# A fused network kernel: token blocks kept resident, routing steps spread out, weight splits moved, the down product in fp32, and two shared tiles placed behind the routed blocks

## The chip, the cores and the metric

One core of one Trainium2 chip. The metric is the device time of one execution in microseconds (us). Engines in the text: TensorE (PE in rows, PEld for its weight loads), VectorE (DVE), ScalarE (ACT), GpSimd (POOL), and SyncE (SP), which here only issues DMAs.

## What is computed

Two layers over x of 4 batches x 256 tokens x 256 channels, with a context of the same tokens x 128 channels. Each layer adds a gated mixing step and a gated feed-forward step:

```python
x = x + tanh(g_xattn[0]) * selective_scan(ctx, layernorm(x), ...)
x = x + tanh(g_ffn[0])   * bitlinear_ffn(layernorm(x), w1, w2)
x = x + tanh(g_xattn[1]) * cross_attention(layernorm(x), ctx, ...)   # 16 heads of 128
x = x + tanh(g_ffn[1])   * moe_ffn(layernorm(x), ...)
```

The change is in the last one. With xm the normalised x (1024 tokens x 256):

```python
scores = softmax(xm @ gate_weight.T)                 # 8 experts
w, idx = top_k(scores, 2); w = w / sum(w)
routed = sum over the 2 picks of w * ((silu(xm @ w_gate[e].T) * (xm @ w_up[e].T)) @ w_down[e].T)  # inner size 176
shared = (silu(xm @ sw_gate.T) * (xm @ sw_up.T)) @ sw_down.T                                      # inner size 352
```

## The kernel before, in words

The program is one instruction stream for each engine, with semaphores between them. Up to the routed blocks the order of an engine's steps is planned by hand: `plan()` (L151) yields (time, step, index) with times counted in heads of attention, the table `AT` gives each step's time, `AFTER` adds an offset for each engine, and `in_order` (L203) sorts the steps of one engine by that. So a changed number in `AT` moves a step ahead of others or behind them in an engine's queue, and every later step of the queue waits behind it.

**Attention** runs 64 heads (4 batches x 16). A head `n` on TensorE is `scores` (L692), `probs_T` (four transposes, L704), `values` (L717) and `project_out` (L728), with one or two heads in flight between them; projections of later heads (`piece`, through L474) are mixed in up to head 57. VectorE takes the row maximum (`head_max`, L1462), the reciprocal (L1472) and copies the value product out of PSUM (L1478); ScalarE does the exponentials (L1057) and copies the transposed probabilities (L1065); GpSimd normalises them (L1752). The heads' scores may run two ahead of the exponentials, and there is one PSUM buffer for the value product.

**Routing** of a batch starts when its last head is done: `m_stat`, `m_xn` (normalise), `m_T`, `m_route` (logits), `m_pick` (top 2), `m_mask` (L1528: one compare for each of 2 token tiles x 2 picks, counts so far), `m_rank` (ranks by matmul), `m_pos` (L1545: place of each token in the slot table), `m_scatter` (L1762: four indirect DMAs on GpSimd's queue write the token rows, with their own ids in column 256, into the table `slots` in DRAM) and `m_weight`. For batches 0 to 2 these steps lie among the heads of the next batch; for batch 3 (suffix 3 in `AT`) they follow the last head. `m_blocks` (L1562) works out, for 23 blocks of 128 slots, the first row and the expert of each. `slots` is filled ahead of that with rows that point to unused output rows: nine DMAs, DRAM to DRAM (L442, L443).

**Splits.** Most products are taken as three products of fp32r operands (`three`, L470): high x high, high x low, low x high. So weights and activations are split: ScalarE casts to the high part, GpSimd subtracts it from the fp32 value to get the low part. `w_split` does that for 22 chunks of weights: 0 to 2 shared, 3 to 13 routed gate and up (512 columns each), 14 to 21 routed down. `x_split` does it for the normalised tokens (GpSimd for batches 0 to 2, VectorE for batch 3). The raw weights are loaded into `eraw` and `sraw`; the low parts overwrite them in place.

**Shared tiles.** 8 tiles of 128 tokens. On TensorE: `s_gu` (12 products of 352 columns), `s_T` (3 transposes), `s_down` (9 products of 256). Between them `s_silu` and `s_hi` on ScalarE, `s_mul`, `s_lo` and `s_out` (adds to x) on VectorE.

**Routed blocks.** 23 blocks. SyncE loads block k's 128 rows from `slots` into one of 6 slots (`NXB`); from block 6 on it waits until block k-6 was transposed and stored. TensorE: `b_xT` (2 transposes, L809), `b_gu` (6 products, through L474), `b_hT` (2 transposes, L828), `b_down` (6 products of 256 columns over 88 rows). ScalarE: `b_xH`, `b_silu`, `b_hH` (cast of the transposed hidden values), `b_y` (copy of the result, 3 buffers). VectorE: `b_xL`, `b_mul`, `b_hL` (difference). GpSimd stores each block with an indirect DMA (`store`, L1784) to `by_slot`, by the ids in the rows.

**End.** When all stores have landed SyncE reads `by_slot` back in four DMAs (L462), VectorE adds 16 weighted pieces to x (L1650), and four DMAs write the output (L466).

## Time and profile before

| what | us |
|---|---|
| median of 3 runs (lowest, highest) | 716.1 (716.03, 718.59) |
| the profiled execution's own time | 715.64 |
| its span, first to last instruction | 713.8 |
| busy in it: TensorE, VectorE, GpSimd, ScalarE | 581.4, 492.1, 442.8, 373.4 |
| mean granted TensorE clock | 0.925 of full speed |

How to read it: the span is what the instructions cover; the execution adds what lies around it. A busy sum over the whole span hides that the stages have different limits, so the argument goes by stages and by what each engine waited for. The granted clock is a share of 2.4 GHz: 1.00 is that level and 0.50 is 1.2 GHz, and a value in between is a stretch with both.

### The profile page before, as it was taken

To read this page: it belongs to the slowest core of one execution; us is meant where nothing else is said; L and a number is where in the kernel's file an instruction comes from. 1 tells how busy PE (TensorE), PEld (TensorE's weight loads), DVE (VectorE), ACT (ScalarE), POOL (GpSimd) and SP (SyncE) were. 2 spreads that over 40 slices of the span, in tenths; PEclk is the share of its full clock that TensorE was granted. 3 is DMA by queue.
4 is the path that set the end of the run, shared out by engine and by line. 5 is a ranking of instruction groups with operands and counts; after the bars stand their busy time and mean duration, and the time that the engine had idled before them with its cause. 6 is when DMAs were issued, how large, how long until landed. Compare 5 with 4: busy or idle time off the path is not lost.

```text
span 713.8 us, 9939 instructions
## 1 busy us (share of the span) xinstructions
PE 581.4 (81%) x2792; PEld 440.9 (62%) x2792; DVE 492.1 (69%) x1107; ACT 373.4 (52%) x837; POOL 442.8 (62%) x430
## 2 busy tenths in 40 slices
PE   4789689666966989999889998999987777889870
PEld 3444345323534777777677777788776657777760
DVE  4697978979985687868869689666774416534334
ACT  2888785582633835476344773444434733234430
POOL 1097778694757776677587776877757982113340
PEclk9989889986997999999999999999989979979985
DMA  9500011000059000000000000500004000212225
GB/s 319 221 2 0 0 60 59 0 0 1 0 206 331 18 0 1 1 1 1 1 31 1 0 1 20 214 1 1 1 1 133 1 0 8 68 38 90 89 74 185
DMA packets 13725, 38.96 MB, mean 55 GB/s; under 512 B 2752, under 2 KB 9280, under 8 KB 12072
## 3 DMA queue, kind: packets, MB, share of 16 engines
q1 hardware_dynamic: 11800, 33.21, 13.8%
q0 software_dynamic: 1872, 5.12, 2.0%
q8 instruction: 24, 0.39, 0.2%
q14 instruction: 29, 0.24, 0.1%
HBM read 32.15 MB, written 15.51 MB: 67 GB/s over the span
## 4 chain that ended last, share of the span: by engine, by line
PE 24%; DVE 17%; issue 14%; POOL 10%; DMA 3%; ACT 2%; SPq 0%; POOLq 0%; DVEq 0%; ACTq 0%
PE ps L474 6%; PE ps L717 5%; PE ps L692 4%; PE ps L728 4%; DVE hs L1462 3%; POOL by_slot L1787 3%; POOL elow L1782 2%; DVE rr L1434 2%; POOL slots L1769 1%; PE ps L704 1%; DMA sraw<-in_dn 1%; PE ps L680 1%; DVE stage L1456 1%; DVE x L1650 1%; ACT work L1057 1%
## 5 line engine op out<-in xcount | busy, mean ns | idle before, releaser
L1057 ACT ACTIVATE work<-ps,hs,rq 128x256 f32<-128x256 f32 x128 | 71.1, 559 | 110.7 <-DVE hs L1467 110.6
L1687 POOL TENSOR_TENSOR work<-work,bcz 128x512 f32<-128x512 f32 x64 | 81.8, 1290 | 19.5 <-DVE work L1293 19.4
L547 PE MATMUL ps<-work,nwin 128*128 128x512 f32 x128 | 74.8, 668 | 12.5 <-DVE stage L1299 7.1
L1732 POOL TENSOR_TENSOR work<-work 128x512 f32<-128x512 f32 x60 | 62.3, 1039 | 30.1 <-ACT work L1050 29.6
L728 PE MATMUL ps<-G,work 128*128 128x256 f32 x256 | 70.5, 400 | 12.2 <-DVE work L1478 12.2
L1462 DVE TENSOR_REDUCE hs<-ps 128x2 f32<-128x512 f32 x64 | 44.0, 687 | 44.6 <-PE ps L692 44.6
L717 PE MATMUL ps<-work,ctxn 128*128 128x256 f32 x256 | 71.8, 406 | 0.0
L1752 POOL TENSOR_TENSOR work<-work,hs 128x512 f32<-128x512 f32 x64 | 66.7, 1042 | 7.9 <-DVE hs L1472 7.9
L1050 ACT COPY work<-ps 128x512 f32<-128x512 f32 x64 | 37.7, 589 | 60.6 <-PE ps L474 60.5
L692 PE MATMUL ps<-stage 128*128 128x256 f32 x256 | 66.7, 383 | 0.4 <-DVE work L1293 0.4
L474 PE MATMUL ps<-rA,xT 128*128 128x512 f32 x192 | 58.9, 445 | 5.0 <-ACT work L1050 2.2
L1787 POOL DMA_INDIRECT by_slot<-work x23 | 22.0, 958 | 64.5 <-ACT work L1133 64.2
L728 PEld LDWEIGHTS ps<-G,work 128*128 128x128 f32 x256 | 45.4, 197 | 19.5 <-DVE work L1478 15.3
L692 PEld LDWEIGHTS ps<-stage 128*128 128x128 f32 x256 | 48.9, 192 | 10.2 <-issue 1.2
L717 PEld LDWEIGHTS ps<-work,ctxn 128*128 128x128 f32 x256 | 50.4, 203 | 7.0
L570 PE MATMUL ps<-rA,sel 128*128 128x512 f32 x64 | 49.4, 772 | 4.9 <-DVE work L1293 4.7
L1293 DVE TENSOR_TENSOR_SCAN work<-ps,work 128x512 f32<-128x512 f32 x43 | 51.8, 1211 | 0.7 <-ACT ps L945 0.4
L1434 DVE TENSOR_REDUCE rr<-work 128x4 f32<-128x512 f32 x60 | 40.6, 676 | 16.4 <-POOL work L1732 16.3
L704 PE MATMUL ps<-ident,work 128*128 128x128 f32 x256 | 39.3, 277 | 12.6 <-POOL work L1752 12.6
L1743 POOL TENSOR_TENSOR rv<-rr,nhalf 128x4 f32<-128x4 f32 x32 | 33.3, 1040 | 26.1 <-DVE rr L1437 25.7
L945 ACT ACTIVATE ps<-ps,nacol 128x510 f32<-128x510 f32 x64 | 42.7, 670 | 11.9 <-PE ps L570 11.8
L474 PEld LDWEIGHTS ps<-rA,xT 128*128 128x128 f32 x192 | 38.1, 202 | 15.6 <-ACT bcz L1007 3.1
(280 smaller groups left out, 1486.4 us busy)
## 6 DMA issues: line engine op xcount, KB each, us to landing
slots<-in_fill SPq DMA_DIRECT2D x8, 1028.0 KB, 15.5
work<-slots SPq DMA_DIRECT2D x23, 128.5 KB, 2.1
eraw<-in_gu SPq DMA_DIRECT2D x1, 2816.0 KB
stage<-in_w SPq DMA_DIRECT2D x2, 1024.0 KB, 9.2
G<-in_Wo SPq DMA_DIRECT2D x1, 2048.0 KB, 12.2
stage<-by_slot SPq DMA_DIRECT2D x4, 512.0 KB, 5.7
sraw<-in_sh SPq DMA_DIRECT2D x1, 1088.0 KB
x<-in_x SPq DMA_DIRECT2D x1, 1024.0 KB, 7.5
```

What stands on the lines that cost most here:

```text
L474: last = pe.matmul(out, a, r, start=(n == 0), stop=(n == len(terms) - 1))
L547: pe.matmul(ps[:, Y_BANK, :], nwin[:, P - CH - CH * jj:2 * P - CH - CH * jj], hC[n % HC], start=(jj == 0), stop=(jj == JT - 1)).then_inc(s ...
L692: last = pe.matmul(ps[:, n % 2, qt * S:qt * S + S], qT[:, G_ % RING, a, qt * P:qt * P + P], kT[:, G_ % RING, a, :], start=True, stop=True)
L717: last = pe.matmul(ps[:, 4, 0:S], ctxn[:, 2 * b + kt, :], PT[n % 3][:, kt, :], start=(kt == 0), stop=(kt == 1))
L728: last = pe.matmul(ps[:, 5, qt * DM:qt * DM + DM], Us[n % 3][:, qt * P:qt * P + P], G[:, h, :], start=(h == 0 and qt == 0), stop=(h == H - ...
L1057: act.activation(Pb[n % 4][:, qt, :], ps[:, n % 2, qt * S:qt * S + S], ACT.Exp, bias=hs[:, n % 4, 2 + qt:3 + qt], scale=rq[:, (n // GRP) % ...
L1293: dve.tensor_tensor_scan(hb[n % HB], dA[n % 3], dBu[n % DB], 0.0, ALU.mult, ALU.add).then_inc(s["scan_done"], 1)
L1434: dve.tensor_reduce(rr[:, p % 4, :], psq[p % 2].rearrange("p (a c) -> p a c", a=GRP), AX.X, ALU.add).then_inc(s["prs"], 1)
L1462: dve.tensor_reduce(hs[:, n % 4, 0:2], ps[:, n % 2, :].rearrange("p (a k) -> p a k", a=2), AX.X, ALU.max).then_inc(s["hmax"], 1)
L1687: pool.tensor_tensor(hC[n % HC], hb[n % HB], Cs[hf], ALU.mult).then_inc(s["hc_done"], 1)
L1732: pool.tensor_tensor(psq[p % 2], praw[p % 4], praw[p % 4], ALU.mult).then_inc(s["psq_done"], 1)
L1752: pool.tensor_tensor(Pb[n % 4], Pb[n % 4], hs[:, n % 4, 6:8].unsqueeze(2).to_broadcast([P, 2, S]), ALU.mult).then_inc(s["pnorm_done"], 1)
```

## The change

1. **Resident blocks.** All 23 blocks have rows of their own in SBUF (`xrows`: 10 in `work`, 13 in `G`, which is free after attention). SyncE loads them one after the other with no wait for a store; they count on six semaphores, in groups of 1, 2, 4, 5, 5 and 6 loads.
2. **Down in fp32.** `b_down` is two fp32 products with the raw fp32 weights; `b_hH` and `b_hL` become one copy on VectorE (`b_hT_out`); the eight down chunks of `w_split` go (22 chunks become 14).
3. **Splits.** Chunks 0 to 2: cast on ScalarE late in attention (0 behind the exponentials of head 63), difference on VectorE. Chunks 3 to 13: cast and difference (GpSimd) among the shared tiles; eight of the eleven differences stand ahead of the last batch's scatters in GpSimd's queue. The `x_split` of batches 0 to 2 is VectorE's, among heads 60 to 62.
4. **Routing.** In attention `m_mask` moves behind the next head's value copy and its four compares become one instruction on 32 elements; `m_rank` and `m_pos` come about a head later; the four scatters are steps of their own, one for each head. For the last batch (names with `z_`) the steps are placed anew.
5. **Shared tiles.** Tile 0's `s_gu` stands ahead of the last head's `values`, tile 1's `s_gu` right behind its `project_out`, and on VectorE `s_mul` of tile 1 ahead of the last batch's statistics. Tiles 6 and 7 run behind the last routed block on all engines (`AHEAD` = 6; `turn` and `before_turn` give the counts that they wait for).
6. **Others.** The slot table is filled behind the load of WvT. Slot ids are ordered so that a partition's 8 tokens x 2 picks are adjacent in `by_slot`; the read-back is two DMAs and goes to `eraw`, once the last block's gate and up products are done.

```diff
-NXB = 6
+XB_GROUPS = [1, 2, 4, 5, 5, 6]
+XB_GROUP = [g for g, n in enumerate(XB_GROUPS) for _ in range(n)]
+AHEAD = 6
-WCHUNKS = 22
+WCHUNKS = 14
...
-    "m_stat": 10.53, "m_xn": 11.7, "m_T": 11.91, "m_route": 12.73, "m_pick": 13.31, "m_mask": 13.75, "m_rank": 14.5, "m_pos": 15.0,
-    "m_scatter": 15.4, "m_weight": 15.9,
+    "m_stat": 10.53, "m_xn": 11.7, "m_T": 11.91, "m_route": 12.73, "m_pick": 13.31, "m_mask": 14.3, "m_rank": 15.5, "m_pos": 16.2,
+    "m_weight": 17.3, "m_scatter": 16.8,
...
+    for j in range(3):
+        yield END - 4.5 + 0.8 * j, "w_split", j
+    for j in range(3, WCHUNKS):
+        yield END + 0.3 + 0.3 * (j - 3), "w_split", j
     for b in range(B - 1):
-        yield END - 6.5 + 1.3 * b, "x_split", b
+        yield END - 7.2 + 0.9 * b, "x_split", b
...
+    for i in range(AHEAD):
+        t = END + 0.72 * i
+        yield (END - 1.45 if i == 0 else END - 0.5 if i == 1 else t + AT["s_gu"]), "s_gu", i
+        yield from at(t, i, "s_T", "s_down")
...
+def turn(i):
+    return i if i < AHEAD else BLOCKS + i
+def before_turn(i):
+    return i - 1 if i < AHEAD else AHEAD + BLOCKS
...
             for k in range(BLOCKS):
                 row = sp.value_load(blocks[0:1, 8 + k:9 + k], min_val=0, max_val=SLOTS - P)
-                if k >= NXB:
-                    sp.wait_ge(s["b_xT"], k - NXB + 1)
-                    sp.wait_ge(s[f"stored{(k - NXB) % NYB}"], 16 * ((k - NXB) // NYB + 1))
-                sp.dma_start(xb[k % NXB], d["slots"][bass.ds(row, P), :]).then_inc(s[f"ld_xb{k % NXB}"], 16)
+                if k == 10:
+                    sp.wait_ge(s["x3_done"], B)
+                sp.dma_start(xrows[k], d["slots"][bass.ds(row, P), :]).then_inc(s[f"ld_xb{XB_GROUP[k]}"], 16)
             for j in range(NYB):
                 sp.wait_ge(s[f"stored{j}"], 16 * len(range(j, BLOCKS, NYB)))
-            sp.wait_ge(s["s_up"], NT)
-            for b in range(B):
-                sp.dma_start(both[:, 2 * b:2 * b + 2], d["by_slot"][2 * S * b:2 * S * b + 2 * S, :].rearrange("(i p s) c -> p i s c", i=2, s=2)
-                             ).then_inc(s[f"ld_both{b // 2}"], 16)
+            sp.wait_ge(s["b_gu"], BLOCKS)
+            for h in range(2):
+                sp.dma_start(both[:, 4 * h:4 * h + 4], d["by_slot"][0:2 * T, :].rearrange("(p i s) c -> p i s c", i=NT, s=2)[:, 4 * h:4 * h + 4]
+                             ).then_inc(s[f"ld_both{h}"], 16)
...
-                three(pe, ps[:, 6 + k % 2, 0:DM],
-                      [(bhH[k % 2][:, c * P:c * P + P], bhL[k % 2][:, c * P:c * P + P], DH[c][:, bass.ds(e, 1), :], DL[c][:, bass.ds(e, 1), :])
-                       for c in range(2)]).then_inc(s["down_done"], 1)
+                for c in range(2):
+                    last = pe.matmul(ps[:, 6 + k % 2, 0:DM], bh[k % 2][:, c * P:c * P + P], DN[c][:, bass.ds(e, 1), :],
+                                     start=(c == 0), stop=(c == 1))
+                last.then_inc(s["down_done"], 1)
...
-                for j in range(2):
-                    for slot in range(2):
-                        link(dve.tensor_scalar(mask[:, j, slot, :], iota8[:, :], rt[:, 2 * b + j, 2, slot:slot + 1], None, ALU.is_equal))
+                link(dve.tensor_tensor(mask, iota8[:, :].unsqueeze(1).unsqueeze(1).to_broadcast([P, 2, 2, E]),
+                                       rt[:, z, 2, 0:2].unsqueeze(3).to_broadcast([P, 2, 2, E]), ALU.is_equal))
...
+            for name in ("s_gu", "s_T", "s_down"):
+                for i in range(AHEAD, NT):
+                    mine[name](i)
```

## Rows read from the trace of the kernel before

**Rows 1.** Stages: us, busy of each engine (instructions), TensorE clock, DMA share, GB/s.

```profile
340.00:545.50 205.50, 189.78 (x1029) 159.59 (x1029) 153.33 (x425) 96.28 (x247) 150.50 (x152) 0.98 0.10 35
545.50:587.40 41.90, 29.88 (x122) 22.87 (x120) 11.69 (x26) 25.89 (x58) 38.07 (x31) 0.84 0.02 4
587.40:626.10 38.70, 31.32 (x216) 29.52 (x215) 23.35 (x83) 11.46 (x31) 5.40 (x7) 0.97 0.11 35
626.10:693.20 67.10, 58.99 (x367) 52.87 (x368) 25.80 (x70) 29.77 (x91) 20.13 (x21) 0.91 0.24 74
693.20:713.80 20.60, 0.31 (x3) 0.10 (x1) 7.75 (x16) 0.37 (x1) 1.92 (x2) 0.56 0.51 173
```

**Rows 2.** Waits of TensorE, 340 to 548: us in total, times, longest.

```profile
PE ps L728 <- DVE work L1478: 6.3, 3, 2.8
PE ps L704 <- POOL work L1752: 4.1, 3, 1.5
```

**Rows 3.** Two stretches behind such waits, columns as in rows 1.

```profile
354.00:358.00 4.00, 4.00 (x13) 3.23 (x13) 2.50 (x13) 0.21 (x1) 2.04 (x2) 0.57 0.00 0
524.00:532.00 8.00, 7.20 (x22) 5.90 (x23) 4.62 (x15) 1.68 (x5) 3.08 (x3) 0.57 0.01 2
```

**Rows 4.** The last heads: a wait, ScalarE's first cast, GpSimd's differences.

```profile
PE ps L704 <- POOL work L1752: 9.8, 6, 3.5
...
547.47 0.78 ACT L1088 CAST rA<-sraw 128x704 fp32r<-128x704 f32 x1 [6.75 <-DMA sraw<-in_dn]
...
L1782 POOL TENSOR_TENSOR elow<-eraw,rA 128x512 fp32r<-128x512 f32 x11 | 13.8, 1282 | 0.0
```

**Rows 5.** Chain of waits, one head: start, us, what.

```profile
533.65 0.44 PE ps L704 x4
534.09 0.86 PE ps L728 x4
```

**Rows 6.** VectorE's timeline: the split of the last batch's tokens.

```profile
601.27 0.68 DVE L1589 TENSOR_TENSOR stager<-cstage,stager 128x512 fp32r<-128x512 f32 x1
```

**Rows 7.** Timelines of TensorE and VectorE: tiles 6 and 7, last addition.

```profile
613.13 0.33 PE L474 MATMUL ps<-rA,stager 128*128 128x352 f32 x1
616.45 0.33 PE L474 MATMUL ps<-rA,stager 128*128 128x352 f32 x1
618.39 0.28 PE L474 MATMUL ps<-rA,workr 128*128 128x256 f32 x1
...
625.63 0.48 DVE L1611 SCALAR_TENSOR_TENSOR x<-ps,tg,x 128x256 f32<-128x256 f32 x1 [2.12 <-PE ps L474]
```

**Rows 8.** The first load (chain of waits) and the third one's issue.

```profile
611.91 2.21 DMA work<-slots
...
614.15 0.33 SPq L457 DMA_DIRECT2D work<-slots  x1
```

**Rows 9.** VectorE: the four compares with GpSimd busy, and idle.

```profile
439.06 2.52 DVE L1538 TENSOR_SCALAR inT<-iota,xp 128x8 f32<-128x8 f32 x4
...
599.25 1.03 DVE L1538 TENSOR_SCALAR inT<-iota,xp 128x8 f32<-128x8 f32 x4
```

**Rows 10.** Routed blocks: first, last store; two blocks on TensorE; its waits.

```profile
634.72 0.96 POOL L1787 DMA_INDIRECT by_slot<-work  x1 [25.82 <-ACT work L1133]
...
694.48 0.96 POOL L1787 DMA_INDIRECT by_slot<-work  x1 [0.30 <-issue]
...
633.87 0.38 PE L809 MATMUL ps<-ident,work 128*128 128x128 f32 x2
...
635.19 0.36 PE L474 MATMUL ps<-rK,stager 88*128 x1
...
635.99 0.38 PE L809 MATMUL ps<-ident,work 128*128 128x128 f32 x2
...
PE ps L809 <- DMA work<-slots: 7.1, 8, 1.8
```

**Rows 11.** VectorE's combine at the end, 16 instructions.

```profile
702.13 9.07 DVE L1650 SCALAR_TENSOR_TENSOR x<-stage,tcw,x 128x256 f32<-128x256 f32 x16 [9.74 <-DMA stage<-by_slot]
```

More of the change, by code:

```diff
@@ L176, in plan @@
             yield 16 * (b - 1) + AT[name + "1" if b == 1 and name != "a_lnT" else name], name, b
-    routing = ("m_stat", "m_xn", "m_T", "m_route", "m_pick", "m_mask", "m_rank", "m_pos", "m_scatter", "m_weight")
+    routing = ("stat", "xn", "T", "route", "pick", "mask", "rank", "pos", "weight")
     for b in range(B - 1):
-        yield from at(16 * b + 15, b, *routing)
+        for name in routing:
+            yield 16 * b + 15 + AT["m_" + name], "m_" + name, b
+        for j in range(4):
+            yield 16 * b + 15 + AT["m_scatter"] + .9 * j, "m_scatter", 4 * b + j
@@ L434, in _ @@
             sp.dma_start(work[:, 0:2048], d["WvT"]).then_inc(s["ld_wv"], 16)
+            for c in range(8):
+                sp.dma_start(d["slots"][T * c:T * c + T, :], d["fill"][T * c:T * c + T, :]).then_inc(s["ld_fill"], 16)
+            sp.dma_start(d["slots"][8 * T:SLOTS, :], d["fill"][8 * T:SLOTS, :]).then_inc(s["ld_fill"], 16)
             sp.wait_ge(s["wq_done"], 1 + QUANT // 3)
@@ L780, in s_T @@
             def s_T(i):
-                pe.wait_ge(s["mul_done"], i + 1)
+                pe.wait_ge(s["mul_done"], turn(i) + 1)
                 if i == 0:
@@ L1170, in _ @@
                     b_silu(k + 1)
-                if 0 <= k < BLOCKS:
-                    b_hH(k)
                 if 0 <= k - 1:
                     b_y(k - 1)
+            for name in ("s_gu", "s_T"):
+                for i in range(AHEAD, NT):
+                    mine[name](i)
         @block.vector
@@ L1636, in _ @@
                         m_stat=m_ln, m_xn=m_xn, m_T=m_T, m_route=m_route, m_pick=m_pick, m_mask=m_mask, m_pos=m_pos, m_weight=m_weight,
-                        m_blocks=m_blocks, x_split=x_split, s_gu=s_mul, s_T=s_lo, s_down=s_out)
+                        z_stat=m_ln, z_xn=m_xn, z_T=m_T, z_route=m_route, z_pick=m_pick, z_mask=m_mask, z_pos=m_pos, z_weight=m_weight,
+                        z_blocks=m_blocks, x_split=x_split, w_split=w_split, s_gu=s_mul, s_T=s_lo, s_down=s_out)
             in_order("dve", mine)
@@ L1644, in _ @@
                 if 0 <= k:
-                    b_hL(k)
+                    b_hT_out(k)
+            for name in ("s_gu", "s_T", "s_down"):
+                for i in range(AHEAD, NT):
+                    mine[name](i)
             for b in range(B):
-                dve.wait_ge(s[f"ld_both{b // 2}"], 32)
+                dve.wait_ge(s[f"ld_both{b // 2}"], 16)
                 for i in range(2 * b, 2 * b + 2):
```

173 lines of the change are left out of this document (79 added, 94 removed).

## The prediction

> **What bounds it now.** I read the stage table first [rows 1]. It cuts the span at four events: scores of head 59, end of the last head, first routed block, last but one store. From 340 to 545.5 us TensorE is busy 190 of 205 us, so that stretch is its own work plus a few gaps. In 545.5 to 587.4 it is busy 30 of 42 us at a mean clock of 0.84 while GpSimd is busy 38: there GpSimd sets the pace. In 587.4 to 626.1 (shared tiles over the last batch's routing) TensorE has 31 of 39 us and GpSimd only 5. In 626.1 to 693.2 (23 routed blocks) TensorE has 59 of 67 at 0.91. The last 20 us are the last stores, the read-back, 16 combines and the output. The span is 713.8, the execution took 715.6, the median of the three runs is 716.1: the sum is made against 715.6, and 0.5 is added at the end.
>
> **1. Routing inside attention (up to 545.5).** For batches 0, 1 and 2, m_mask sits on VectorE ahead of the copy that frees a head's value product, and four scatters in a row sit on GpSimd ahead of a head's normalisation. TensorE waits 6.3 us in 3 waits for the first, 4.1 us in 3 for the second [rows 2]. After two of the mask gaps the mean clock is 0.57, so the 1.2 GHz level for most of it, over 4 and 8 us [rows 3]: 0.43 x 12 = 5.2 us of lost work. Together 15.6. The change puts the value copy ahead of the mask, turns four compares into one, and gives each scatter a head of its own. What is late next: head_max behind the mask, and behind it the softmax of that head, which TensorE asks for only after the next head's products; and on GpSimd a normalisation behind one scatter instead of four, where GpSimd is busy 150 of 205 us. VectorE is busy 153 of 205 [rows 1], so some of the time will come back as other waits. Bounds: all 15.6, and on the other side a loss of 2 (12 scatters that each put 0.2 into a head that had none). Nothing removed here was cheap to TensorE, so I stay nearer the first end: three quarters, **-11.7**.
>
> **2. Last heads (545.5 to 587.4, 41.9 us).** ScalarE stood 6.75 us for the last weight load, then TensorE 9.8 us for GpSimd, which ran eleven 512-wide differences of 1.28 and eleven others between normalisations [rows 4]. The change takes all of it out of here: three shared chunks go to VectorE, eight down chunks vanish, eleven come later; the x splits of batches 0 to 2 go to VectorE, one under each of three heads. What is left is TensorE's own: a product pair of 128x256 takes 0.86, a head's transposes 0.44 [rows 5]. From scores 59 on there are 5 score, 8 value and 9 output products (22 x 0.86 = 18.9) and 8 groups of transposes (3.5): 22.4. The first shared tile moves ahead of the last head's products: +1.9. The new wait: on VectorE w_split 0 to 2 stand between the value copies of heads 60 to 62. Each is a difference of 0.93 (0.68 for 512 columns [rows 6], 704 here) behind ScalarE's cast of 0.78 [rows 4], and behind it are queued the reciprocal of head 63 and the value copies, for which TensorE waits. By laying the steps out I get 2.5 us for that at head 60 and 1 for the last copies: 27.8; 1.5 more for a spell at 1.2 GHz after that gap: 29.3. **-12.6**. Bounds: 26 (no wait) and 34 (half clock through the drain).
>
> **3. Shared tiles (38.7 us to the first block).** A tile in the steady part takes 3.32 [rows 7]; two fewer, -6.6. The start is a chain, and it changes: the 1.94 of tile 1's gate and up products no longer stand between transpose and logits on TensorE (-1.9), but VectorE now has s_mul of tile 1, which waits for them, ahead of the statistics (+1.6, an estimate from the same row). Also new: eleven casts of about 0.6 on ScalarE between its tile work, and on GpSimd eight differences of 1.28 ahead of the four scatters, each behind a cast that comes late. Laid out in order, the last scatter lands some 3 us ahead of the end of tile 5, and the first load takes 2.2 [rows 8], so the load is just covered. But the small VectorE instructions of the routing chain now run beside a busy GpSimd. **The row on that:** four compares take 1.03 with GpSimd idle and 2.52 with it busy [rows 9], 0.37 each and up to a whole GpSimd instruction for one. Seven instructions of the chain up to the places read two SBUF tensors; if each waits out a 1.28 difference they cost 7 x 1.1 = 7.7, if none does, 0. The row lies at a third of that, so I take **+3**. 38.7 - 6.6 - 0.3 + 3 = 34.8: **-3.9**. Bounds: -7 and +1.
> The Trainium skill, SBUF — State Buffer, section "Who interferes with whom", says that a VectorE instruction with two SBUF inputs and a GpSimd instruction that reads SBUF shut each other out for a whole instruction. By that rule alone the full 7.7 would be due, and this stage would gain nothing (+0.8); the trace agrees in direction, with 2.52 for 1.03. It is rival A below, whose numbers come from the rows.
>
> **4. Routed blocks.** The first store starts 8.6 us after 626.1, the last at 694.48, so 22 intervals take 59.8 [rows 10]. Where no load is missing, two blocks begin 2.12 apart (633.87, 635.99) and TensorE has no gap. The last three intervals are shorter, as fewer parts are left: 4.4 together. 19 x 2.12 + 4.4 = 44.7, so 15.1 is waiting and the low clock behind it; 7.1 us of it show as waits for the load of a block [rows 10], which stands behind a store six blocks back. With 23 resident blocks no load waits for a store: the queue issues one each 1.12 us (two issues are 2.24 apart [rows 8]), so block k has landed long before 2.2k, groups of up to six included. Down in fp32: two products of 256 columns, 0.86 [rows 5], for the 0.80 from 635.19 to 635.99 [rows 10]: 0.06 x 23 = 1.4. ScalarE loses a cast a block; VectorE's difference becomes a copy of the same size. **-13.7**. Bounds: -15 and -9 (if the three store buffers or ScalarE's order hold a block at 2.4).
>
> **5. Two tiles at the end.** Behind the last block: two products of 1.94 (616.45 to 618.39), then transposes, casts, down products and additions, which took 7.7 from 618.39 to 626.1 with another tile's down among them [rows 7]; I take 7.2. So 11.1 after the last block's down, which is about 1 us ahead of the last store: 693.5 + 11.1 = 704.6, where the combine now starts at 702.13 [rows 11]. **+2.4**. Bounds 0 and +5 (products at half clock). The read-back comes in two loads with 8 KB in one piece for each partition instead of four with 1 KB pieces; it only has to be no later than the tiles. Nothing for it; with the tiles gone from there a slower one would count in full.
>
> **6. At no cost:** the fill of the slot table (nine DMAs, DRAM to DRAM) moves from behind the last scan to behind the WvT load; the loads behind it in that queue wait for weights of a much later step. The new slot ids are constants. Cover gone, a fill would cost a load behind it up to its own landing time.
>
> Sum: -11.7 - 12.6 - 3.9 - 13.7 + 2.4 = -39.5, so 676.1, and against the median 676.6, say 676.5.
>
> **Rivals.**
> A. The routing chain beside GpSimd costs in full, 7.7 instead of 3, and tile 3, behind the block table on VectorE, comes late as well: 681 to 684. For it: rows 9. Against: GpSimd itself waits for ScalarE's casts there. 0.17.
> B. Attention does not close up, since VectorE is the limit around batches 0 and 1: 2.7 of the 11.7 come, 685.5. For it VectorE's load; against, that the waits end on two named instructions. 0.13.
> C. The gaps in the drain of the heads or ahead of the first block are followed by a low clock for longer, once more as in 524 to 532 [rows 3]: 5 us, 681. 0.10.
> D. The change does not do what it says in the routed part: a loop of cast, difference, product, copy and store is the limit and not the load; blocks of 2.5, 19 x 0.35 = 6.7, 683. Against it stands the stretch at 2.12. 0.06.
> E. The other side: the routed stage stays at 1.2 GHz. 23 blocks at twice 2.18 are 50 more: 726, slower than before. It decides if gaps like those of rows 2, after which rows 3 show the low level, come again and again in that stage; with some 2.1 us of work in a block of 2.2 none is due. 0.03.
> F. All of 1 comes, and the shared stage pays nothing beside GpSimd: 676.5 - 3.9 - 3 = 669.6. 0.06.
> The forecast has 0.45; its own range is 671 to 681.
>
> **How the numbers follow.** Centres of all but E lie in 664 to 690, and that range holds them with the bounds of one part at its worse end; I leave 2 in 10 outside for several parts going the same way. About 0.5%, 3.6 us, is what a measurement of this kernel can tell from no change. All cases but E gain far more: 0.96 faster, 0.01 same, 0.03 slower.
>
> **What would show it.** TensorE's waits for the value copy and the normalisation near 350, 440 and 525 us gone and the clock at 1.00 there; 27 to 31 us from scores 59 to the last output product, and no GpSimd differences in it; eleven of them in the shared stage, with VectorE's small two-input instructions at 0.2 (F) or at 1 us and more (A); the first block about 35 us after the last head; blocks 2.2 apart with no wait for a load; the combine starting behind the last s_out and not behind the read-back. The prediction is wrong if blocks stay above 2.4, if scores 59 comes less than 6 us earlier, or if the first block waits for its load.

## The result and the profile after

The changed kernel takes **691.1 us** (median of four, 689.4 to 694.5) against 716.6 for the kernel before beside it: ratio 0.9645, 95% interval 0.9598 to 0.9692. The prediction was 676.5 with a range of 664 to 690, so the direction is right, the time lies 1 us above the range, and the gain of 25.6 us is two thirds of the 39.5 forecast.

To say where the rest stayed I cut both profiled executions at the same events: the queue's load of ctxn behind the scan, the first score product of head 59, the end of the last output product of the heads, the first transpose of a routed block, the first and the last store of a block, the first combine, the end. Each length is a difference of two times of a timeline; the lengths of a row add up to its span.

| us | to ctxn load | to scores 59 | last heads | shared stage | to first store | 22 intervals | to combine | to end | span |
|---|---|---|---|---|---|---|---|---|---|
| before | 203.3 | 342.2 | 42.2 | 38.4 | 8.6 | 59.8 | 7.7 | 11.7 | 713.8 |
| after | 201.3 | 332.6 | 34.3 | 41.9 | 10.0 | 47.7 | 8.1 | 11.7 | 687.6 |
| difference | -2.0 | -9.7 | -7.9 | +3.5 | +1.4 | -12.1 | +0.4 | 0 | -26.2 |
| predicted | 0 | -11.7 | -12.6 | -3.9 | (with the next) | -13.7 | +2.4 | 0 | |

The stage table of the changed kernel, at those events (columns as in [rows 1]):

```profile
533.90:568.20 34.30, 28.04 (x135) 22.95 (x134) 16.09 (x35) 15.85 (x38) 8.73 (x9) 0.95 0.08 21
568.20:610.10 41.90, 29.39 (x154) 27.03 (x154) 27.73 (x71) 14.64 (x35) 19.22 (x18) 0.76 0.11 33
610.10:667.80 57.70, 56.98 (x330) 52.04 (x331) 25.54 (x70) 22.68 (x70) 21.12 (x23) 0.94 0.29 88
667.80:687.60 19.80, 6.24 (x42) 5.34 (x40) 10.91 (x24) 1.88 (x6) 0.95 (x1) 0.78 0.48 173
```

In the last heads GpSimd went from 38 busy us to 9 and TensorE's share rose from 30 of 42 to 28 of 34. The routed stage has TensorE busy 57 of 57.7, so the waits for loads are gone. The shared stage is the odd one: two tiles fewer, and it is longer than before; TensorE is busy 29 of 42 at a mean clock of 0.76, where [rows 1] had 31 of 39 at 0.97. The waits of TensorE from 530 to 615 us (total, times, longest):

```profile
PE ps L742 <- DVE work L1491: 5.9, 5, 2.1
PE ps L752 <- DVE work L1515: 4.3, 1, 4.3
PE ps L769 <- DVE inT L1553: 3.1, 1, 3.1
PE ps L805 <- DVE work L1614: 2.1, 1, 2.1
```

The first is in the last heads: the output product waits for the copy of the value product. The other three are in the shared stage: the transposes of the routing's rows, the ranks (which wait for the last sum of the mask), and a tile's transposes. VectorE's timeline beside the third and the fourth (start, length, idle time before in brackets):

```profile
584.52 1.20 DVE L1549 TENSOR_TENSOR inT<-iota,xp 128x32 f32<-128x32 f32 x1
585.76 1.19 DVE L1551 TENSOR_TENSOR inT<-inT 128x16 f32<-128x16 f32 x1
586.98 1.18 DVE L1552 TENSOR_TENSOR inT<-inT 128x8 f32<-128x8 f32 x1
588.19 1.19 DVE L1553 TENSOR_TENSOR inT<-inT 128x8 f32<-128x8 f32 x1
...
599.61 3.48 DVE L1568 TENSOR_TENSOR xp<-xp 128x2 f32<-128x2 f32 x1
```

and GpSimd's, in the same stretch:

```profile
584.38 4.98 POOL L1799 TENSOR_TENSOR elow<-eraw,rA 128x512 fp32r<-128x512 f32 x4 [1.01 <-ACT rA L1106]
...
599.30 3.76 POOL L1799 TENSOR_TENSOR elow<-eraw,rA 128x512 fp32r<-128x512 f32 x3
```

Four instructions on 8 to 32 elements take 1.2 us each, side by side with four weight differences of 1.25; one on two elements takes 3.48 beside three. Behind the gaps the clock drops (columns as in [rows 1]):

```profile
574.00:584.00 10.00, 8.67 (x37) 8.21 (x38) 3.22 (x16) 4.88 (x11) 3.23 (x4) 0.53 0.01 2
590.00:597.00 7.00, 6.34 (x28) 5.94 (x28) 5.92 (x23) 1.60 (x5) 3.36 (x3) 0.52 0.05 19
610.10:618.00 7.90, 7.18 (x27) 6.62 (x28) 2.93 (x8) 2.12 (x6) 0.00 (x0) 0.53 0.44 121
```

A granted clock of 0.52 to 0.53 is the 1.2 GHz level for nearly all of 10, 7 and 8 us; the last stretch is the start of the routed blocks, where the first store comes 10.0 us after the first transpose instead of 8.6.

### The profile page after: what moved, and what is told of

Its sections match the earlier page's. It is cut to its first block, busy times and chain, and to the rows that moved or that the text cites. A ratio compares the mean times of both kernels' runs of the same rounds, so it can differ in the third digit from the quotient of the medians.

```text
span 687.6 us, 9694 instructions
## 1 busy us (share of the span) xinstructions
PE 572.1 (83%) x2740; PEld 439.5 (64%) x2746; DVE 503.4 (73%) x1101; ACT 361.6 (53%) x806; POOL 425.8 (62%) x416
## 4 chain that ended last, share of the span: by engine, by line
PE 39%; DVE 19%; issue 6%; ACT 4%; POOL 3%; DVEq 0%; ACTq 0%; POOLq 0%
PE ps L488 13%; PE ps L706 5%; PE ps L731 5%; PE ps L742 4%; DVE hs L1475 3%; PE ps L858 3%; PE ps L694 2%; PE ps L718 2%; DVE rr L1447 2%; ACT work L1077 1%; DVE x L1671 1%; DVE stage L1467 1%; DVE work L1491 1%; PE ps L825 1%; DVE stage L1469 1%
## 5 line engine op out<-in xcount | busy, mean ns | idle before, releaser
L561 PE MATMUL ps<-work,nwin 128*128 128x512 f32 x128 | 71.1, 639 | 12.8 <-DVE stage L1312 7.1
L742 PE MATMUL ps<-G,work 128*128 128x256 f32 x256 | 68.6, 392 | 8.3 <-DVE work L1491 8.2
L1475 DVE TENSOR_REDUCE hs<-ps 128x2 f32<-128x512 f32 x64 | 44.0, 688 | 42.6 <-PE ps L706 42.5
L731 PE MATMUL ps<-work,ctxn 128*128 128x256 f32 x256 | 68.1, 389 | 0.0
L488 PE MATMUL ps<-rA,xT 128*128 128x512 f32 x192 | 56.3, 430 | 7.2 <-DVE x L1405 3.2
L742 PEld LDWEIGHTS ps<-G,work 128*128 128x128 f32 x256 | 44.7, 194 | 14.7 <-DVE work L1491 10.7
L584 PE MATMUL ps<-rA,sel 128*128 128x512 f32 x64 | 48.0, 750 | 5.8 <-DVE work L1306 5.8
L731 PEld LDWEIGHTS ps<-work,ctxn 128*128 128x128 f32 x256 | 48.5, 195 | 6.1
L488 PE MATMUL ps<-rA,stager 128*128 (+1 forms) x156 | 49.1, 368 | 0.7 <-DVE stager L1634 0.7
L965 ACT ACTIVATE ps<-ps,nacol 128x510 f32<-128x510 f32 x64 | 42.7, 669 | 11.8 <-PE ps L584 11.6
L488 PEld LDWEIGHTS ps<-rA,xT 128*128 128x128 f32 x192 | 36.2, 193 | 17.8 <-DVE x L1405 4.0
L1764 POOL TENSOR_TENSOR rq<-rr,nhalf 128x4 f32<-128x4 f32 x32 | 33.8, 1056 | 21.0 <-DVE rr L1450 20.2
## 6 DMA issues: line engine op xcount, KB each, us to landing
G<-in_Wo SPq DMA_DIRECT2D x1, 2048.0 KB, 12.1
```

Source lines behind the costliest of these rows:

```text
L488: last = pe.matmul(out, a, r, start=(n == 0), stop=(n == len(terms) - 1))
L561: pe.matmul(ps[:, Y_BANK, :], nwin[:, P - CH - CH * jj:2 * P - CH - CH * jj], hC[n % HC], start=(jj == 0), stop=(jj == JT - 1)).then_inc(s ...
L731: last = pe.matmul(ps[:, 4, 0:S], ctxn[:, 2 * b + kt, :], PT[n % 3][:, kt, :], start=(kt == 0), stop=(kt == 1))
L742: last = pe.matmul(ps[:, 5, qt * DM:qt * DM + DM], Us[n % 3][:, qt * P:qt * P + P], G[:, h, :], start=(h == 0 and qt == 0), stop=(h == H - ...
L1475: dve.tensor_reduce(hs[:, n % 4, 0:2], ps[:, n % 2, :].rearrange("p (a k) -> p a k", a=2), AX.X, ALU.max).then_inc(s["hmax"], 1)
L1764: pool.tensor_tensor(dst, rr[:, p % 4, :], nhalf[:, 0:GRP], ALU.pow).then_inc(s["prv_done"], 1)
```

## The experiments

Thirteen kernels gave a result, in five groups (e2 to e4; c1 and e5 to e7; e8 to e10; e11 and e12; e13); a group shares its chip and the runs of the kernel before. Where an edit adds lines, the line numbers behind it are one to nine higher in its rows. All are edits of the changed kernel. A fourteenth (e1, the differences made on 8 of their columns) gave no result. This table has the stages of each profiled run, as above:

| kernel | median | to ctxn | to scores 59 | last heads | shared | to first store | 22 intervals | to combine |
|---|---|---|---|---|---|---|---|---|
| c1_after_again | 691.9 | 205.4 | 333.5 | 32.7 | 42.7 | 8.5 | 47.7 | 9.0 |
| e2_xsplit_pool | 687.1 | 202.1 | 332.6 | **30.5** | 42.6 | 9.9 | 47.7 | 8.1 |
| e3_splits_early | 683.0 | 203.5 | 333.7 | 34.4 | **34.7** | 7.2 | 47.7 | 8.1 |
| e4_no_tiles_behind | 698.8 | 206.1 | 333.7 | 34.4 | **47.4** | 8.7 | 47.7 | **7.5** |
| e5_memset_not_diff | 681.8 | 203.9 | 333.8 | 34.4 | **34.7** | 7.2 | 47.7 | 8.1 |
| e6_half_down | 683.3 | 202.2 | 332.6 | 34.3 | 41.8 | 9.7 | **39.1** | 7.8 |
| e7_all_moved | 675.0 | 203.8 | 332.6 | **28.6** | **34.1** | 7.2 | 47.7 | 8.1 |
| e8_mask_first | 689.7 | 203.6 | 332.8 | 34.1 | 42.6 | 7.4 | 47.7 | 8.1 |
| e9_scatters_bunched | 693.0 | 202.3 | **334.6** | 35.6 | 41.7 | 7.5 | 47.7 | 8.1 |
| e10_fill_late | 691.5 | 206.4 | 333.6 | 32.7 | 43.6 | 9.9 | 47.7 | 8.1 |
| e11_mask_four | 703.1 | 205.0 | **344.6** | 32.7 | 43.1 | 9.9 | 47.7 | 8.5 |
| e12_routing_old | 701.3 | 206.1 | **342.3** | 32.1 | 42.9 | 9.6 | 47.7 | 8.1 |
| e13_fused_only | 691.5 | 202.0 | **335.3** | 33.5 | 42.4 | 8.7 | 47.7 | 8.1 |

### The same kernel again

> The changed kernel as it is, beside the other kernels of this group, so that their times have a base on the same chip. 689 to 694 us as before; between scores of head 59 and the last project_out 34.3 us, from there to the first transpose of a block 41.9, stores 2.17 apart. If the stretch up to head 59 comes out 2 to 6 us later or earlier than the 533.9 of the first trace, as it did in two of the variants, that stretch moves by itself, and differences between kernels are read from stage to stage.

691.9 us (690.5 to 695.4), ratio 0.9652 (0.9599 to 0.9706). This row gives the yardstick for all others: with not one instruction changed the way to the ctxn load took 205.4 instead of 201.3, the last heads 32.7 instead of 34.3 (clock 1.00 instead of 0.95) and the first store 8.5 instead of 10.0. So the 2.0 us that the first column seemed to gain belong to no edit, and a difference of 2 us in one of these three columns, in one trace, proves nothing by itself. The other columns hold to 1 us or better between these two traces.

### The shared stage: weight differences beside the routing chain

e3 moves the eleven remaining chunks. The first eight go into the drain of the heads, the others ahead of the logits:

```diff
-        yield END + 0.3 + 0.3 * (j - 3), "w_split", j
+        yield (END - 2.6 + 0.19 * (j - 3) if j < 11 else END + 0.65 + 0.01 * (j - 11)), "w_split", j
```

> The changed kernel with the eleven remaining weight casts and differences placed elsewhere: chunks 3 to 10 in the drain of the heads, ahead of the last batch's statistics, where GpSimd is idle; chunks 11 to 13 right behind the normalised rows of the routing, ahead of the logits. Nothing is left out. Theory (the differences beside the routing chain cost about 7 us in the shared stage): mask to place at 0.2 each, the stage of 42.3 us falls to 35 or so, 7 us off, 684, with at most 1 us given back in the drain by ScalarE's casts. Rival 1 (ScalarE is the limit of the drain): what the stage gains the drain loses, 689 to 692. Rival 2 (the chain waits for something else): no change in the stage, 691 or more.

683.0 us (682.6 to 684.9), ratio 0.9482 (0.9410 to 0.9553). The stage fell by 7.2, the drain gave nothing back (34.4), and the first store came 7.2 instead of 10.0 us after the first transpose, at full clock. The mask's instructions on VectorE:

```profile
586.43 0.19 DVE L1549 TENSOR_TENSOR inT<-iota,xp 128x32 f32<-128x32 f32 x1
586.66 0.17 DVE L1551 TENSOR_TENSOR inT<-inT 128x16 f32<-128x16 f32 x1
586.87 0.17 DVE L1552 TENSOR_TENSOR inT<-inT 128x8 f32<-128x8 f32 x1
587.07 0.17 DVE L1553 TENSOR_TENSOR inT<-inT 128x8 f32<-128x8 f32 x1
```

This moves ScalarE's casts too, so e5 leaves every place and every wait alone and changes only what GpSimd does once a cast is there (the low parts of the routed gate and up weights are left out of the output):

```diff
-                pool.tensor_tensor(low, raw, high.bitcast(F32), ALU.subtract).then_inc(s["wsplitL"], 1)
+                pool.memset(low.bitcast(F32), 0.0).then_inc(s["wsplitL"], 1)
```

> The changed kernel with GpSimd's eleven weight differences (chunks 3 to 13) replaced by fills with zero of the same 512 columns: GpSimd still waits for each cast and writes the same tile, but reads nothing from SBUF; the low parts of the routed gate and up weights are left out of the output. Theory (it is GpSimd's reading instruction that holds VectorE's two-input instructions): mask, sums and place take 0.2 us each though GpSimd is busy beside them, the stage falls from 41.9 to 35 to 37, 684. Rival 1 (any busy GpSimd holds them, reading or not): they take about the length of a fill each, and the stage falls only as far as a fill is shorter than 1.28. Rival 2 (the casts on ScalarE are the cause, not GpSimd): stage within 2 us of 41.9.

681.8 us (679.7 to 684.9), ratio 0.9505 (0.9452 to 0.9559); the stage 34.7, as in e3. A fill takes 0.53. The stage alone can't say whether it is the shorter instruction or the missing read that helps; the timelines can. First GpSimd's in e5:

```profile
587.43 0.53 POOL L1799 MEMSET elow<- 128x512 f32 x1 [1.76 <-ACT rA L1106]
588.38 0.53 POOL L1799 MEMSET elow<- 128x512 f32 x1 [0.43 <-ACT rA L1106]
...
597.83 1.48 POOL L1799 MEMSET elow<- 128x512 f32 x3
```

and VectorE's beside it:

```profile
587.40 0.58 DVE L1548 CAST xp<-rti 128x16 f32<-128x16 uint32 x1
588.02 0.19 DVE L1549 TENSOR_TENSOR inT<-iota,xp 128x32 f32<-128x32 f32 x1
588.25 0.17 DVE L1551 TENSOR_TENSOR inT<-inT 128x16 f32<-128x16 f32 x1
588.45 0.17 DVE L1552 TENSOR_TENSOR inT<-inT 128x8 f32<-128x8 f32 x1
588.66 0.17 DVE L1553 TENSOR_TENSOR inT<-inT 128x8 f32<-128x8 f32 x1
...
598.62 0.15 DVE L1568 TENSOR_TENSOR xp<-xp 128x2 f32<-128x2 f32 x1
598.80 0.53 DVE L1569 TENSOR_SCALAR xp<-xp 128x2 f32<-128x2 f32 x1
```

From 588.38 to 588.91 a fill runs, and the two-input sums at 588.45 and 588.66 take their 0.17 beside it; the instruction on two elements that took 3.48 beside three differences takes 0.15 beside the fills (598.62). But a one-input cast at 587.40 and a one-input operation with a constant at 598.80 (0.17 in the first trace, at 603.12, with GpSimd idle by then) last until the fill ends, 0.58 and 0.53. So two kinds of exclusion show, the second in one case each: two-input instructions are held by a GpSimd instruction that reads, casts and one-input arithmetic also by one that only writes. The Trainium skill, SBUF — State Buffer, section "Who interferes with whom", states just that: a VectorE instruction with two SBUF inputs contends with GpSimd's reads and not with its writes, while copies, casts and tensor_scalar can take the whole shared pair of ports when their operands meet its conditions. The trace agrees in both halves. Rival 2 (the casts) falls, since they are all still there; rival 1 falls for the two-input instructions.

### The last heads: x splits and shared weight splits on VectorE

```diff
 def x_split(b):          # in the list of VectorE
+    if b < B - 1:
+        return
 ...
+def x_split(b):          # in the list of GpSimd, AFTER x_split 0.7
+    if b == B - 1:
+        return
+    pool.wait_ge(s["xmh"], b + 1)
+    pool.tensor_tensor(xmL[:, :, b * S:b * S + S], xmf[:, :, b * S:b * S + S], xmH[...].bitcast(F32), ALU.subtract).then_inc(s["xml"], 1)
```

> The changed kernel with the x splits of batches 0 to 2 moved from VectorE back to GpSimd, which is idle for 15 us there. Read from scores of head 59 to the last project_out (34.0 us in the changed kernel). Theory (x_split waits on VectorE for ScalarE's cast, and head_max behind it is late, so exponentials, transposes and TensorE follow: heads 4.2 apart, not 3.0): the waits of 1.8 and 0.9 us on head 61 and 62 go, the stretch is 30 to 31 us, 3 us off the time, 688. Rival (the pace is ScalarE's, whose casts come in these heads wherever the split is made): the stretch stays at 33 to 34, no change in the time, 691. Other side: GpSimd's splits now meet VectorE's two-input instructions and the normalisations, and it is 1 us slower.

687.1 us (685.5 to 688.8), ratio 0.9531 (0.9457 to 0.9604). The last heads fell from 34.3 (32.7 in c1) to 30.5. In the changed kernel VectorE's timeline shows how they were held:

```profile
549.23 0.17 DVE L1485 RECIPROCAL hs<-hs 128x2 f32<-128x2 f32 x1 [1.27 <-ACT work L1077]
550.23 0.84 DVE L1599 TENSOR_TENSOR stager<-cstage,stager 128x512 fp32r<-128x512 f32 x1 [0.83 <-ACT stager L1097]
550.99 0.41 DVE L1491 COPY work<-ps 128x256 f32<-128x256 f32 x1
551.32 0.67 DVE L1475 TENSOR_REDUCE hs<-ps 128x2 f32<-128x512 f32 x1
...
554.61 0.89 DVE L1607 TENSOR_TENSOR slow<-sraw,rA 128x704 fp32r<-128x704 f32 x1 [2.42 <-ACT rA L1106]
```

The split at 550.23 idles 0.83 for ScalarE's cast, which itself stands behind that head's exponentials, then works 0.84; behind it stand the value copy and head_max, and ScalarE needs head_max for the next exponentials. It is a ring of two engines that wait for each other, once a head, for three heads. The split at 554.61 idles 2.42 for the cast of the first shared chunk, with a value copy behind it. What e2 leaves is that second wait.

### Both, and the shared splits behind the value copies

e7 has the edits of e2 and e3 and, in VectorE's table of offsets:

```diff
-            "f_hT": 0.16, "f_down": 0.32, ... "x_split": 0.2,
+            "f_hT": 0.16, "f_down": 0.32, ... "x_split": 0.2, "w_split": 0.75, "z_stat": -0.2,
```

> The changed kernel with both edits that gained: x splits of batches 0 to 2 on GpSimd, chunks 3 to 10 in the drain and 11 to 13 behind the routing rows; besides, on VectorE the differences of the shared chunks behind the value copies of heads 60 and 61 instead of ahead of them, and the statistics of the last batch ahead of the product of shared tile 1. Nothing is left out. Theory (the gains are of different stretches and add up): 3.8 from the drain and 7.2 from the shared stage, 1 to 2 from the value copies, 1 from the statistics, 2.5 from the routed stage's start at full clock: 676 to 680. Rival (GpSimd, with some 14 us of differences in a drain of 30, now holds the last normalisations or the x splits meet VectorE's two-input instructions): the drain stays at 32 to 34, 683.

**675.0 us** (673.9 to 676.0), ratio 0.9409 (0.9366 to 0.9451), against 691.9 for the changed kernel on the same chip: 16.9 better, and the best of all. The last heads took 28.6 against e2's 30.5, so the copies ahead of the shared splits were worth 1.9 on top of e2 (both at a clock of 1.00); the shared stage took 34.1. Its first wait (the transposes of the routing's rows) went from 4.3 to 2.9. GpSimd's eight differences in the drain do hold up the statistics: they run 10.25 us from 558.08, VectorE has the variances ready at 567.12, and GpSimd's power for the deviation follows only at 568.28, right behind the differences. The first wait is shorter all the same.

### The two tiles behind the last block

```diff
-AHEAD = 6
+AHEAD = 8
```

> The changed kernel with all eight shared tiles under the routing of the last batch and none behind the last block. Theory (the two tiles behind cost what they took off the front, less what they hide of the read-back): the shared stage 6 to 7 us longer, the combine starts 6 to 8 us after the last store by the read-back instead of 8.1 by the tiles; 6 us slower, 697. Rival (the stage is set by the routing chain and the load, not by the tiles, so two more tiles fit under it): the stage grows by 2 us at most, and the end shortens by 0.4 to 1.5; 690 to 692.

698.8 us (694.0 to 699.2), ratio 0.9670 (0.9591 to 0.9750). The shared stage grew by 5.4, where 6.6 was the price of two tiles; the combine came 7.5 instead of 8.1 us after the last store, behind the read-back:

```profile
685.51 9.07 DVE L1671 SCALAR_TENSOR_TENSOR x<-eraw,tcw,x 128x256 f32<-128x256 f32 x16 [10.06 <-DMA eraw<-by_slot]
```

So behind the blocks two tiles cost 0.6, since the read-back takes nearly as long anyway. Placing them there is a clear gain. By stages it is 5.4 - 0.6 = 4.8; the medians differ by 7, and 2 of that I can't place. The way to the ctxn load, 206.1 in this trace, moves by that much from run to run.

### The routed pace

One of the two fp32 down products of a block (the second half of the hidden columns is left out of the routed output):

```diff
-                for c in range(2):
-                    last = pe.matmul(..., start=(c == 0), stop=(c == 1))
+                for c in range(1):
+                    last = pe.matmul(..., start=(c == 0), stop=(c == 0))
```

> The changed kernel with one of the two fp32 down products of each routed block; the second half of the hidden columns is left out of the routed output. Read from the distance of the stores, 2.17 on the mean of 22. Theory (TensorE's own work sets the pace of a block): 0.43 less for each, 1.75 apart, 9.5 us off the stage and off the time, 681. Rival (the loop of ScalarE's copy, VectorE's product and copy, and the gap of 0.22 between the hidden transposes and down sets it): stores stay at 2.1 or more, at most 1.5 us off. Between: the gap grows by part of what the product leaves.

683.3 us (681.0 to 685.3), ratio 0.9537 (0.9494 to 0.9580). The 22 intervals fell from 47.7 to 39.1, 0.39 each; in the steady part the stores went from 2.27 to 1.84 apart, the whole 0.43 of the product. TensorE sets the pace, and the loop of the other engines would allow at least 1.84. One block on TensorE in the changed kernel:

```profile
639.77 0.41 PE L488 MATMUL ps<-rA,stager 128*128 x1
...
640.81 0.38 PE L844 MATMUL ps<-ident,work 128*88 128x128 f32 x2
641.03 0.60 PE L858 MATMUL ps<-eraw,stage 88*128 x2
641.46 0.59 PE L858 MATMUL ps<-sraw,stage 88*128 x2
641.89 0.39 PE L825 MATMUL ps<-ident,G 128*128 128x128 f32 x2
642.03 0.41 PE L488 MATMUL ps<-rA,stager 128*128 x1
```

From 639.77 to 642.03 is 2.26. The down products take 641.03 to 641.89 = 0.86, as costed. From the hidden transposes to the down products it is 0.22. In the kernel before, in the block of [rows 10], the transposes start at

```profile
635.05 0.38 PE L828 MATMUL ps<-ident,work 128*88 128x128 f32 x2
```

and the down product at 635.19, 0.14 behind them. So 2.12 + 0.06 + 0.08 = 2.26: the 0.08 had no term.

### Routing inside attention

Five kernels take the edits of batches 0 to 2 apart. e8 puts mask, rank and places back at their old points:

```diff
-    ... "m_mask": 14.3, "m_rank": 15.5, "m_pos": 16.2,
+    ... "m_mask": 13.75, "m_rank": 14.5, "m_pos": 15.0,
```

> The changed kernel with the routing's mask, rank and places of batches 0 to 2 back at their old points of the plan, the mask ahead of the copy of a head's value product on VectorE; the one compare instead of four stays. Read between 340 us and the scores of head 59, and on TensorE's waits there. Theory (most of the 11.7 of attention came from the mask's place: 6.3 of waits in 3, and the low clock behind two of them): the three waits of the value products come back at 1 to 2 us each, less than before as one compare stands for four, a spell at half clock behind one or two of them; 3 to 7 us longer. Rival (the wait was the four compares' length and not their place): within 1 us.

689.7 us (688.0 to 693.0), ratio 0.9614 (0.9559 to 0.9670). To scores 59 it took 332.8: nothing lost. My theory fell here. The compare was still fused, so this shows the place to be worth nothing beside the fused compare, and not what it is worth alone.

e9 bunches the scatters again:

```diff
-            yield 16 * b + 15 + AT["m_scatter"] + .9 * j, "m_scatter", 4 * b + j
+            yield 16 * b + 15 + AT["m_scatter"] + .01 * j, "m_scatter", 4 * b + j
```

> The changed kernel with the four scatters of batches 0 to 2 again in a row on GpSimd ahead of one head's normalisation. Theory (the bunch held the normalisation, 4.1 us of waits in 3): TensorE's waits ahead of the transposes of the probabilities come back, 3 to 4 us in 3, and some low clock: 4 to 6 us longer up to head 59. Rival (GpSimd is ahead enough now that the scatters' point in the plan is later): within 1 us.

693.0 us (691.0 to 695.2), ratio 0.9663 (0.9617 to 0.9709). It took 334.6 to scores 59, so 1 to 2 us were lost, not 4 to 6.

e11 has the old places of e8 and four compares for one:

```diff
-                link(dve.tensor_tensor(mask, ..., ALU.is_equal))
+                for j in range(2):
+                    for slot in range(2):
+                        link(dve.tensor_scalar(mask[:, j, slot, :], iota8[:, :], rt[:, 2 * b + j, 2, slot:slot + 1], None, ALU.is_equal))
```

> The changed kernel with the mask of batches 0 to 2 back ahead of the value copy, and with four compares again instead of one (in the last batch too). With the place alone undone the way from the scan's last load to the scores of head 59 stayed at 332.8 us (332.6 to 333.7 in the other variants of the changed kernel, 342.2 before), so the place alone bought nothing. Theory (the four compares, 2.5 us with GpSimd busy, were what the copy waited for; place and length gain only together or by the length): waits for the value copy of 4 to 6 us in 3 come back, with half clock behind, and this way is 337 to 341 us. Rival (neither: the gain came from the scatters and the logits' place): 333 to 334. The shared stage: up to 1.5 us longer by the longer mask beside GpSimd's differences.

703.1 us (700.8 to 705.4), ratio 0.9791 (0.9734 to 0.9848). It took 344.6 to scores 59: 11 to 12 lost against the changed kernel and 11.8 against e8, from which only the compares differ. TensorE's wait for the value copy is back to the 6.3 in 3 of [rows 2]. In the last batch, beside GpSimd's differences, VectorE's timeline has

```profile
598.66 4.83 DVE L1551 TENSOR_SCALAR inT<-iota,xp 128x8 f32<-128x8 f32 x4
```

and GpSimd's

```profile
598.52 4.94 POOL L1800 TENSOR_TENSOR elow<-eraw,rA 128x512 fp32r<-128x512 f32 x4 [1.00 <-ACT rA L1106]
```

Each compare waits out one whole difference.

e12 has all of the routing's edits undone (those of e11, the scatters in a row, and scatters, weights and logits at their old points), and e13 is e12 with the one compare kept:

```diff
-    "m_weight": 17.3, "m_scatter": 16.8,
+    "m_weight": 15.9, "m_scatter": 15.4,
```

> The changed kernel with the whole routing of batches 0 to 2 as before: mask ahead of the copy with four compares, four scatters in a row at their old point, weights and logits at their old points. Theory (those edits together are the whole of attention's gain): 341 to 343 us from the scan's last load to the scores of head 59, as before, with waits of 6 us in 3 for the value copy and 4 us in 3 for the normalisation; with the variant of the mask alone it gives what the scatters add. Rival (part of the gain is elsewhere in the change, as the x splits or a load that is no longer there): under 340.

> The routing of batches 0 to 2 wholly at its old places (mask ahead of the value copy, scatters in a row at the old point, logits and weights at the old points), but with one compare instead of four. From the scan's last load to the scores of head 59 it took 342.3 us with all of it old, 344.6 with compares and mask old, 332.8 with the mask's place old, 334.6 with the scatters in a row, 332.6 to 333.7 with nothing old. Theory (the length of the four compares is what held the value copy, and the places and the scatters are worth 1 to 2 us): 333 to 335. Rival (the places matter once all of them are old, as the rows of waits for the normalisation before suggest): 338 to 341.

e12: 701.3 us (699.2 to 702.4), ratio 0.9764 (0.9713 to 0.9816), and 342.3 to scores 59, the 342.2 of before: these edits are the whole of attention's gain. e13: 691.5 us (689.6 to 694.5), ratio 0.9639 (0.9579 to 0.9700), and 335.3. TensorE's waits in e13:

```profile
PE ps L718 <- POOL work L1773: 4.1, 3, 1.5
...
PE ps L742 <- DVE work L1491: 1.3, 2, 1.0
```

The fused compare alone brings 342.3 - 335.3 = 7.0 of 9.7, with every place as before. (e11, which undoes less than e12, took 2.3 longer than it; one trace of each does not explain that.) The wait of 4.1 for the normalisation is all still there in e13, and taking it away with the rest is worth only 335.3 less 332.6 to 333.7, 1.6 to 2.7. No run has the four compares at the new places, so what the move would bring without the fused compare is not shown.

### The fill of the slot table

The nine fill DMAs back behind the load of ctxn, where they stood:

```diff
-            for c in range(8):
-                sp.dma_start(d["slots"][T * c:T * c + T, :], d["fill"][T * c:T * c + T, :]).then_inc(s["ld_fill"], 16)
 ...
             sp.dma_start(ctxn[:, :, :], ...).then_inc(s["ld_ctxn"], 16)
+            for c in range(8):
+                sp.dma_start(d["slots"][T * c:T * c + T, :], d["fill"][T * c:T * c + T, :]).then_inc(s["ld_fill"], 16)
 ...
```

> The changed kernel with the nine fills of the slot table behind the load of the scan's last tile, where they stood before, instead of behind a weight load at the front. Theory (their place costs nothing at either end, and the 2 us by which the scan ended earlier in the first trace are its clock, which moves from run to run): the scan ends between 201 and 206 us as in the seven traces so far, every stage behind it within 1 us, time 689 to 694. Rival (the fills delay loads behind them in that queue, so the early place gained): a wait of TensorE or VectorE for a load behind 200 us that the changed kernel has not, 2 us or more.

691.5 us (688.1 to 695.4), ratio 0.9615 (0.9561 to 0.9669). No new wait for a load behind 200 us; 333.6 to scores 59. The shared stage is 43.6 against 41.7 to 43.1 in the other traces that keep its order; with one trace and a clock that moves this is no finding. The place of the fills costs nothing that shows, as predicted.

## Why the prediction came out wrong

**The shared stage (term 3) is the step that failed: -3.9 predicted, +3.5 measured, 7.4 us.** The prediction saw the collision, bounded it by 0 and 7.7, and took +3 because [rows 9] lay at a third. e3 and e5 give 7.2 for it, near the upper end. The row held the reason, had I read GpSimd's timeline beside it. In the kernel before, GpSimd's timeline at the compares that start at 439.06, and behind it the four compares one by one (shortest, median and longest in ns):

```profile
438.43 1.01 POOL L1743 TENSOR_TENSOR rv<-rr,nhalf 128x4 f32<-128x4 f32 x1 [1.99 <-DVE rr L1437]
439.51 1.04 POOL L1747 TENSOR_TENSOR work<-work,rv 128x512 f32<-128x512 f32 x1
440.51 1.04 POOL L1732 TENSOR_TENSOR work<-work 128x512 f32<-128x512 f32 x1
442.46 1.04 POOL L1752 TENSOR_TENSOR work<-work,hs 128x512 f32<-128x512 f32 x1 [0.92 <-DVE hs L1472]
...
L1538 DVE TENSOR_SCALAR inT<-iota,xp x4: 231/596/987, 439.1 to 440.6; 128x8 f32<-128x8 f32 x4
```

The compares end at 441.58, and from 441.55 GpSimd is idle. Two of them took 0.23; the last two took a little under 1.0, one beside each of the 512-column instructions at 439.51 and 440.51. So a compare paid nothing or a whole instruction, and two of four paid because GpSimd had two such instructions to meet them. The third of the estimate was GpSimd's supply, not a share by which two engines overlap. In the new stage four differences run back to back, each of the four mask instructions pays for a whole one, and the later one on two elements pays for three. The compares of the row are also of another kind (one tensor and a constant) than the two-input instructions of the chain; e11 shows that they pay the same beside a difference. Rival A had the mechanism. The rest, 34.7 - 31.8 = 2.9, is the stage without the collision, where I had 34.8 - 3: the start chain still leaves TensorE 3.4 us idle in e3, and the clock of that stage is 0.85, with no term for it. No run takes that part further apart.

**The last heads (term 2): -12.6 predicted, -7.9 measured.** The x splits on VectorE were costed at nothing, "one under each of three heads". That cover did not exist: each waited for a cast queued behind the exponentials, ahead of head_max, and e2 puts their price at 2.2 to 3.8. The shared splits were costed at 3.5 and e7 gives 1.9 for their place. A spell at 1.2 GHz was in the sum; its presence varies (c1 had none). With both mended the stage takes 28.6, a little under the 29.3.

**The routed blocks (term 4): -13.7 predicted, -10.7 measured.** The mechanism held: TensorE waits for no load. That is read from the trace; no run puts the six slots back. Of the 3.0, 1.6 are the 22 intervals (47.7 for 46.1), which is the pace of 2.26 for 2.18, the 0.08 between transposes and down product. The other 1.4 are the first store, behind a stretch at low clock. How much of that the collision of term 3 brings is open: without it the store comes at 7.2 (e3, e5, e7), with it anywhere from 7.4 (e8) to 10.0. Rival D falls with e6.

**Attention (term 1): 9.7 of the predicted 11.7, and not by the steps named.** The prediction gave the credit to both moves, 6.3 + 4.1 of waits and 5.2 of clock. Both waits are gone, but others came. TensorE's longest in the changed kernel, from 335 to 545 us:

```profile
PE ps L488 <- DVE x L1405: 3.2, 2, 1.7
PE ps L694 <- DVE stage L1467: 2.7, 1, 2.7
PE ps L664 <- DVE stage L1469: 2.3, 2, 1.2
```

These are 8.2 us; in the kernel before the last two come to 2.0 and the first is not there. All TensorE's waits of that window went from 16.4 to 13.2, far less than the 10.4 that were removed. The clock did rise, from 0.97 to 1.00 between 440 and 530 us. With so much of the waiting back, it is in part luck that the sum came within 2 us. The runs give 7.0 to the fused compare, nothing to the mask's place once the compare is fused, and 1.6 to 2.7 to the rest. Rival B falls.

**The tiles at the end (term 5): +2.4 predicted, +0.4 measured.** Laid out, the combine came 10.1 us after the last store's start (11.1 - 1); it came 8.1. By e4, 0.6 is what the tiles cost beyond the read-back. **Term 6** held at nothing. The 2.0 to the ctxn load lies within what one kernel shows from run to run, at a clock of 0.94 or 0.92.

Sum of the misses: 7.4 + 4.7 + 3.0 - 2.0 = 13.1 in terms 2 to 5, and 2.0 in attention, which the ctxn load's 2.0 hid in that trace; the profiled execution took 689.4, the median is 1.7 above it. Three of the four have one sign, and the range was too narrow for that: it allowed one part at its worse end.

## What to carry to other kernels

Before moving work to an idle engine, list which short instructions of another engine will run beside it, and if the moved instructions come back to back, price each short one at a whole one of them (one here paid for three); a partial overlap seen elsewhere is not a share to scale by. Ask of every "hidden" step which wait it contains and what is queued behind it: a split that takes 0.84 cost up to 1.3 a head (3.8 over three) because it waited 0.83 for a cast ahead of a step that the cast's engine needed. And when several edits remove one wait, undo them one at a time and all but one: the fused compare that looked like a detail brought 7.0 of the 9.7 that the moves seemed to have gained. Keep each edit alone in turn, the move of the mask too, before calling one of them worthless.

## What was not expected of the hardware

- Beside GpSimd fills of 0.53, VectorE's two-input instructions on 2 to 8 elements took 0.15 to 0.17, while a cast and a one-input operation waited until the fill's end (0.58, 0.53). The kind of both instructions decides, not that the engine is busy.
- One kernel, unchanged, took 201.3 and 205.4 us to the same load, at a mean granted clock of 0.94 and 0.92, and the thirteen variants lay between 202.0 and 206.4. That is more than several of the effects studied here, and only lengths between events showed them.
- Stretches of 7 to 10 us at 0.52 to 0.53 follow idle gaps of TensorE of 3.1 and 4.3 us; ahead of the blocks it is a wait of 2.1, at 604.6. In e5 and e7, whose longest wait ahead of the blocks' first products is 1.3, the first 7 us of the blocks ran at 1.00. But e8 has a wait of 2.0 at the same place, and there they ran at 0.93:

```profile
612.94:619.94 7.00, 6.30 (x38) 5.62 (x39) 3.56 (x10) 2.56 (x8) 0.00 (x0) 0.93 0.46 117
```

So the length of that one wait does not decide it, and what does is not shown here.
